# Attention stage of a three-part block on eight cores: another order of the exponentials, one small operation fewer, small sums moved

## The chip, the cores and the metric

The kernel runs on the 8 cores of one Trainium2 chip. Each core works on its own part of the rows and exchanges nothing with the others. The metric is the device time in microseconds (us) of the slowest core.

## What is computed

The reference is a residual block of three parts. Around the change only the middle one matters (`T = 1024` keys, `D = 128`, `THRESH = 0.01`):

```python
x = x + 0.5 * _L0_ffn_ref(_layernorm(x), w1, b1, w2, b2, wr, br)
x = x + _L0_attn_ref(_layernorm(x), W)
x = x + 0.5 * _L0_ffn_ref(_layernorm(x), w1, b1, w2, b2, wr, br)

# _L0_attn_ref(x, W)
probs = softmax(x @ x.T / sqrt(D))
vacuum_mask = probs < THRESH
vac_sum = where(vacuum_mask, probs, 0.0).sum(-1, keepdims=True)
casimir = broadcast(vac_sum, (B, T, D)) @ W.T
sparse_probs = where(vacuum_mask, 0.0, probs)
sparse_probs = sparse_probs / (sparse_probs.sum(-1, keepdims=True) + 1e-09)
return sparse_probs @ x + casimir * 0.01
```

The feed-forward part routes each row to the best 2 of 4 experts (gates by a softmax over the two logits). Since `vac_sum` is one number for each row, `casimir` is that number times the row sums of `W`.

## The kernel before

A core owns 256 rows (two row tiles of 128, q = 0 and 1) out of a batch of 1024. It computes the first feed-forward part for all 1024 rows (they are the keys), then attention and the second feed-forward part for its own 256 rows. There is no scheduler: each engine has its own instruction list, written out by hand in the order in which it is to run, and semaphores hold them together. An engine runs its list in order.

The attention stage lies between the last residual of the first feed-forward part and the first up-projection of the second (`own_ups(0)`, line 662). Its steps:

- The keys come in three parts `c` of `PARTS`: 0 has four key tiles (512 keys), 1 and END (= 2) have two each (256 keys). TensorE transposes the normalised rows (`normed_T`, L559), ScalarE copies them to `aT` (`aT_copy`, L688).
- `scores(c, q)` (L569) is one matrix product for row tile q and key part c. TensorE takes them by `SCORE_ORDER`: (0,0), (0,1), (1,0), (END,0), (1,1), (END,1).
- `exp(c, q)` on ScalarE (L773) writes `expS` and, with a second instruction that reads the accumulator, the sum `Z_part`. `EXP_ORDER` (L321) turns "exp (c, q) is done" into a semaphore count and has to agree with the order of ScalarE's list (lines 824 to 831).
- VectorE adds the parts: `early_sum(q)` (L1140) takes parts 0 and 1, `threshold(q)` (L1146) adds END and multiplies by 0.01. `keep(q, i)` (L1153) then zeroes what lies below the threshold and sums what stays, over the pieces of `PIECES`: three for q = 0 (256, 256 and 512 keys), two for q = 1 (512 and 512).
- TensorE transposes the kept values (`kept_T`, L576), ScalarE copies them to `keptT` (`keptT_copy`, L688), TensorE multiplies them by the normalised rows (`attend`, L586). Between the scores and the first `kept_T` it runs `keep_warm(WARM_FOR_MASK)`, products of a zero tile that nobody reads (L593), and two more of them before `attend(0, 0)`.
- VectorE's small sums on 128x1 columns: `full_sum(q)` gives `Z` and `inv_Z` (L1160, L1162), `kept_sums(q)` gives `kept_sum`, `vac`, `den`, `vac_share`, `inv_den` (L1168 to L1176). `attention_vacuum(q)` (L1181) adds the dropped share times the row sums of `W` to `X`, `attention_out(q)` (L1188) adds the attended rows.
- `own_norm_start(q)` takes mean and variance of the new rows (L919, L924), GpSimd raises the variance to the power -1/2 (L878), `normalise` (L930) makes `ffn_normed`, `x_T` (L500) transposes it, VectorE copies it for q = 0 (`first_own_copy`, L936), and `own_ups(0)` (L427) starts.

Of the kernel before, what the change touches and what calls it, by code (L numbers as in the profile page):

```python
# [7 lines left out]
ALU = mybir.AluOpType  # L8
# [3 lines left out]
P = 128  # L12
# [8 lines left out]
OT = 2  # L21
# [13 lines left out]
def build(nc, data, out):  # L35

    E, H, D, NT = 4, 4 * P, P, 8
# [34 lines left out]
    NPART = len(PARTS)  # L72
    END = NPART - 1
# [13 lines left out]
    PIECES = [[(0, N // 4), (N // 4, N // 2), (N // 2, N)], [(0, N // 2), (N // 2, N)]]  # L87
# [5 lines left out]
    ADDS_OF_FIRST = 4  # L93


    WARM_FOR_MASK, WARM_FOR_COPY = 5, 2

    OWN_EARLY = 3
    OWN_AHEAD = 2
# [26 lines left out]
    with ExitStack() as ctx:  # L126
        def sb(name, shape, dt=F32):
            return ctx.enter_context(nc.sbuf_tensor(name, shape, dt))
# [9 lines left out]
        def sem(name):  # L138
            return ctx.enter_context(nc.semaphore(name))

        X = sb("X", [P, NT, D])
# [14 lines left out]
        before = sb("before", [P, E, E])  # L156
        neg_mean_rstd = sb("neg_mean_rstd", [P, OT])
        c_exp, c_sum, y_shift = sb("c_exp", [P, E]), sb("c_sum", [P, 1]), sb("y_shift", [P, E])
        w_sum_all = sb("w_sum_all", [P, D])
        warm = sb("warm", [P, GW], F32R)  # L160
        table_warm, exp_warm = sb("table_warm", [P, 1]), sb("exp_warm", [P, 1])

# [6 lines left out]
        class Norm:  # L169
# [30 lines left out]
        expS, kept = sb("expS", [P, OT, N]), sb("kept", [P, OT, N])  # L200
        keptT = sb("keptT", [P, OT, N])
        Z_part, kept_part = sb("Z_part", [P, OT, NPART]), sb("kept_part", [P, OT, NPART])
        Z_early, Z, Z_thresh, kept_sum, inv_Z, vac, vac_share, den, inv_den = (
            sb(n, [P, OT]) for n in ("Z_early", "Z", "Z_thresh", "kept_sum", "inv_Z", "vac", "vac_share", "den", "inv_den"))

        h_ps = ctx.enter_context(nc.psum_tensor("h_ps", [P, NBUF, GW], F32))
        y_ps = ctx.enter_context(nc.psum_tensor("y_ps", [P, YBUF, GW], F32))
# [16 lines left out]
        gelu_b1_done, const_ps, c_step, w_sum_ps, w_sum_done = (  # L224
            sem(n) for n in ("gelu_b1_done", "const_ps", "c_step", "w_sum_ps", "w_sum_done"))
# [15 lines left out]
        att_small = [sem(f"att_small{q}") for q in range(OT)]  # L241
# [5 lines left out]
        def keys(c):  # L247

            return slice(PARTS[c][0] * P, (PARTS[c][0] + PARTS[c][1]) * P)
# [61 lines left out]
        def att_ps(q):  # L311

            return (y_ps[:, 2, :], prep_ps[:])[q][:, 0:D]

        def scores_at(c, q):

            bank = (y_ps[:, 0, :], prep_ps[:])[q] if c == END else h_ps[:, OT * q + c, :]
            return bank[:, 0:PARTS[c][1] * P]

        SCORE_ORDER = [(0, q) for q in range(OT)] + [(c, q) for q in range(OT) for c in range(1, NPART)]  # L320
        EXP_ORDER = [(0, 0), (0, 1), (1, 0), (END, 0), (1, 1), (END, 1)]  # L321

        def scored(c, q):

            return SCORE_ORDER.index((c, q)) + 1

        def exp_count(c, q):

            return EXP_ORDER.index((c, q)) + 1

        def piece_count(q, i):

            return len(PIECES[0]) * q + i + 1

        def piece_ps(q, i):
            u = piece_count(q, i) - 1
            first, end = PIECES[q][i]
            return (h_ps[:, u, :] if u < NBUF else y_ps[:, 1, :])[:, 0:end - first]
# [347 lines left out]
        def _(act):  # L686
            def copy(dst, src):
                return nc.scalar.activation(dst, src, ACT.Copy)  # L688
# [5 lines left out]
            def load_gelu_table():  # L694

                act.wait_ge(ones_done, 1)
                nc.scalar.activation(table_warm[:], ones[:, 0:1], ACT.Gelu)
# [69 lines left out]
            def aT_copy(c):  # L767
                act.wait_ge(aT_ps, c + 1)
                copy(aT[:, keys(c)], aT_ps_of(c)).then_inc(aT_done, 1)

            def exp(c, q):
                act.wait_ge(score_ps, scored(c, q))
                nc.scalar.activation(expS[:, q, keys(c)], scores_at(c, q), ACT.Exp, scale=SCALE,  # L773
                                     accum_out=Z_part[:, q, c:c + 1]).then_inc(exp_done, 1)

            def keptT_copy(q, i):
                act.wait_ge(keptT_ps, piece_count(q, i))
                first, end = PIECES[q][i]
                copy(keptT[:, q, first:end], piece_ps(q, i)).then_inc(keptT_done, 1)
# [43 lines left out]
            normalise_part1()  # L823
            exp(0, 0)
            aT_copy(1)
            exp(0, 1)
            aT_copy(END)
            exp(1, 0)
            exp(END, 0)
            exp(1, 1)  # L830
            exp(END, 1)
            for q in range(OT):
                for i in range(len(PIECES[q])):
                    keptT_copy(q, i)
            load_gelu_table()
            for u in range(OWN_AHEAD):
                early_gelu(FFN1_UNITS + u, 0)
# [76 lines left out]
        def _(dve):  # L914
            ve = nc.vector
# [216 lines left out]

            def W_row_sum_copy():
                dve.wait_ge(w_sum_ps, 1)
                ve.tensor_scalar(w_sum_all[:], y_ps[:, 2, 0:D], 0.01, None, ALU.mult).then_inc(w_sum_done, 1)

            def early_sum(q):

# [4 lines left out]
            def threshold(q):  # L1143
                dve.wait_ge(z_early_done, q + 1)
                dve.wait_ge(exp_done, exp_count(END, q))
                ve.tensor_scalar(Z_thresh[:, q:q + 1], Z_part[:, q, END:END + 1], Z_early[:, q:q + 1], THRESH, ALU.add,  # L1146
                                 ALU.mult).then_inc(thresh_done, 1)

            def keep(q, i):
                if i == 0:  # L1150
                    dve.wait_ge(thresh_done, q + 1)
                first, end = PIECES[q][i]
                ve.scalar_tensor_tensor(out=kept[:, q, first:end], in0=expS[:, q, first:end], scalar=Z_thresh[:, q:q + 1],  # L1153
                                        in1=expS[:, q, first:end], op0=ALU.is_ge, op1=ALU.mult,
                                        accum_out=kept_part[:, q, i:i + 1]).then_inc(kept_done, 1)

            def full_sum(q):

                one = slice(q, q + 1)
                ve.tensor_tensor(Z[:, one], Z_part[:, q, END:END + 1], Z_early[:, one], ALU.add).then_inc(att_small[q], 1)  # L1160
                dve.wait_ge(att_small[q], 1)
                ve.reciprocal(inv_Z[:, one], Z[:, one]).then_inc(att_small[q], 1)  # L1162

            def kept_sums(q):

                one = slice(q, q + 1)
                dve.wait_ge(kept_done, piece_count(q, len(PIECES[q]) - 1))
                ve.tensor_reduce(kept_sum[:, one], kept_part[:, q, 0:len(PIECES[q])], AX.X, ALU.add).then_inc(att_small[q], 1)  # L1168
                dve.wait_ge(att_small[q], 3)
                ve.tensor_tensor(vac[:, one], Z[:, one], kept_sum[:, one], ALU.subtract).then_inc(att_small[q], 1)  # L1170
                ve.scalar_tensor_tensor(out=den[:, one], in0=Z[:, one], scalar=SUM_EPS, in1=kept_sum[:, one],
                                        op0=ALU.mult, op1=ALU.add).then_inc(att_small[q], 1)
                dve.wait_ge(att_small[q], 4)
                ve.tensor_tensor(vac_share[:, one], vac[:, one], inv_Z[:, one], ALU.mult).then_inc(att_small[q], 1)
                dve.wait_ge(att_small[q], 5)
                ve.reciprocal(inv_den[:, one], den[:, one]).then_inc(att_small[q], 1)  # L1176

            def attention_vacuum(q):
                dve.wait_ge(w_sum_done, 1)
                dve.wait_ge(att_small[q], 6)  # L1180
                ve.scalar_tensor_tensor(out=X[:, q, :], in0=w_sum_all[:], scalar=vac_share[:, q:q + 1], in1=X[:, q, :],  # L1181
                                        op0=ALU.mult, op1=ALU.add).then_inc(att_vac, 1)

            def attention_out(q):
                dve.wait_ge(att_vac, q + 1)
                dve.wait_ge(att_small[q], 7)
                dve.wait_ge(att_ps_done, q + 1)
                ve.scalar_tensor_tensor(out=X[:, q, :], in0=att_ps(q), scalar=inv_den[:, q:q + 1], in1=X[:, q, :],  # L1188
                                        op0=ALU.mult, op1=ALU.add).then_inc(att_out, 1)

            def own_norm_start(q):

                dve.wait_ge(att_out, q + 1)
                norm_stats(ffn_norm, q, 1)
                norm_var(ffn_norm, q, 1, NT + q)
# [33 lines left out]
            for u in range(FFN1_UNITS):  # L1229
# [23 lines left out]
                if u in (18, 19, 21, 22):  # L1253
                    i = (18, 19, 21, 22).index(u)
# [45 lines left out]
            keep(0, 1)  # L1300
            early_sum(1)
            keep(0, 2)
            threshold(1)
            full_sum(0)
            keep(1, 0)
            kept_sums(0)
            attention_vacuum(0)
            keep(1, 1)
            full_sum(1)
            attention_out(0)  # L1310
            own_norm_start(0)
            kept_sums(1)
            normalise(ffn_norm, ffn_normed, OWN_PART + 1, 0, 1)
            attention_vacuum(1)
# [61 lines left out]
```

## Time and profile before

| | |
|---|---|
| median of 3 runs | 91.12 us (91.01 to 91.2) |
| the profiled execution's own time | 92.05 us |
| span of its slowest core (core 5) | 90.3 us |
| spans of the other cores | 88.5 to 89.3 us |
| PE busy / weight loads / DVE / ACT / POOL | 84.5 / 71.8 / 65.9 / 58.8 / 20.6 us |

The span runs from a core's first to its last instruction; the execution's own time has the start and the end around it as well. PE is TensorE's matrix products, PEld its weight loads (which overlap them), DVE VectorE, ACT ScalarE, POOL GpSimd. A busy PE is not PE at its peak: products are pipelined, and one that waits for its result to leave the array counts as busy.

### The profile page before, as it was taken

Reading aid. Unit: us, or ns where it says so; the run is one execution under the profiler, and the core shown is the slowest. Engines: PE = TensorE matmul, PEld = TensorE weight load, DVE = VectorE, ACT = ScalarE, POOL = GpSimd, SP = SyncE. Lnnn points to the kernel's source line nnn. Section 1 sums busy time; section 2 is a strip of 40 time slices with the busy share of each in tenths; the row PEclk is TensorE's granted clock in tenths of the full one; section 3 lists DMA queues with packets and bytes.
Section 4 is the critical chain, followed back from the end, with each engine's and each line's share of the span. In section 5 each row is a group of like instructions: output and inputs, shape, how many; then the busy total and the mean of one; then the engine's idle time right before and its main releaser. Section 6 shows DMA issues by size and latency. Waiting matters only on the chain.

```text
span 90.3 us, 1511 instructions; the slowest of 8 cores (88.5 to 90.3 us)
## 1 busy us (share of the span) xinstructions
PE 84.5 (94%) x498; PEld 71.8 (80%) x498; DVE 65.9 (73%) x225; ACT 58.8 (65%) x127; POOL 20.6 (23%) x33
## 2 busy tenths in 40 slices
PE   3999769999999999999999999999999999999990
PEld 3769568866878887877888899995679979999980
DVE  2375057979999898799998978998289871894241
ACT  0733299886979769696868664846875557839210
POOL 5060054280000068583241002207000201000000
PEclk9999999999999999999999999999999999999999
DMA  0979670004720004720000000000000000000001
GB/s 10 269 182 239 193 267 37 0 1 61 305 116 4 0 0 65 305 102 0 0 0 7 0 0 0 0 0 0 0 0 11 0 0 0 0 7 0 0 0 58
DMA packets 2719, 5.05 MB, mean 56 GB/s; under 512 B 536, under 2 KB 1432, under 8 KB 2456
## 3 DMA queue, kind: packets, MB, share of 16 engines
q1 hardware_dynamic: 2136, 4.56, 17.6%
q10 hardware_dynamic: 576, 0.41, 1.5%
q8 instruction: 4, 0.07, 0.3%
q14 instruction: 3, 0.02, 0.1%
HBM read 4.80 MB, written 0.16 MB: 55 GB/s over the span
## 4 chain that ended last, share of the span: by engine, by line
PE 74%; DMA 11%; DVE 7%; ACT 3%; SPq 1%; issue 1%
DMA w_raw<-data 11%; PE h_ps L413 9%; PE h_ps L407 8%; PE h_ps L410 8%; PE y_ps L448 8%; PE y_ps L487 7%; PE y_ps L489 6%; PE y_ps L488 6%; PE y_ps L484 4%; PE h_ps L427 3%; PE y_ps L586 2%; PE h_ps L576 2%; PE prep_ps L586 2%; DVE X L1108 2%; ACT expS L773 1%; DVE aN L930 1%
## 5 line engine op out<-in xcount | busy, mean ns | idle before, releaser
L1046 DVE TENSOR_TENSOR h_lo<-h_ps,h_hi 128x512 fp32r<-128x512 f32 x24 | 16.4, 684 | 2.2 <-ACT h_ps L711 1.9
L707 ACT ACTIVATE h_hi<-h_ps,w_in_sb 128x512 fp32r<-128x512 f32 x19 | 13.1, 691 | 6.0 <-PE h_ps L413 5.6
L711 ACT ACTIVATE h_ps<-h_ps,w_in_sb 128x512 f32<-128x512 f32 x24 | 15.8, 659 | 0.8 <-PE h_ps L413 0.8
L407 PE MATMUL h_ps<-xT_hi,w_hi 128*128 128x512 f32 (+1 forms) x40 | 14.8, 371 | 0.0
L413 PE MATMUL h_ps<-xT_lo,w_hi 128*128 128x512 f32 (+1 forms) x40 | 14.3, 356 | 0.0
L711 ACT ACTIVATE h_full<-h_ps,w_in_sb 128x256 f32<-128x256 f32 x26 | 10.5, 474 | 5.4 <-PE h_ps L413 5.4
L410 PE MATMUL h_ps<-xT_hi,w_lo 128*128 128x512 f32 (+1 forms) x40 | 13.9, 348 | 0.0
L448 PE MATMUL y_ps<-w_raw,h_full 128*128 128x128 f32 x88 | 11.0, 276 | 0.0
L448 PEld LDWEIGHTS y_ps<-w_raw,h_full 128*128 128x128 f32 x88 | 10.4, 192 | 0.1
L487 PE MATMUL y_ps<-h_hi,w_lo 128*128 128x512 f32 x24 | 9.9, 412 | 0.2 <-issue 0.2
L489 PE MATMUL y_ps<-h_hi,w_hi 128*128 128x512 f32 x24 | 9.5, 395 | 0.0
L488 PE MATMUL y_ps<-h_lo,w_hi 128*128 128x512 f32 x24 | 9.5, 395 | 0.0
L413 PEld LDWEIGHTS h_ps<-xT_lo,w_hi 128*128 128x128 f32 x40 | 7.5, 188 | 1.8 <-DVE xT_lo L951 0.7
L407 PEld LDWEIGHTS h_ps<-xT_hi,w_hi 128*128 128x128 f32 x40 | 7.5, 188 | 1.6 <-ACT xT_hi L688 0.4
L410 PEld LDWEIGHTS h_ps<-xT_hi,w_lo 128*128 128x128 f32 x40 | 7.5, 188 | 1.2
L860 POOL TENSOR_TENSOR w_lo<-w_in_sb,w_hi 128x512 fp32r<-128x512 f32 x3 | 3.9, 1285 | 18.5 <-DVE y_sum L1060 12.5
L878 POOL TENSOR_TENSOR ffn_rstd<-ffn_mean_var,neg_half 128x2 f32<-128x2 f32 (+2 forms) x5 | 3.7, 734 | 15.0 <-DVE ffn_mean_var L924 15.0
L598 PE MATMUL h_ps<-warm 128*128 128x512 f32 x13 | 5.3, 577 | 1.5 <-DVE warm L1197 1.5
L1108 DVE SCALAR_TENSOR_TENSOR X<-y_ps,row_gates,X 128x128 f32<-128x128 f32 x11 | 3.4, 344 | 4.0 <-PE y_ps L448 3.8
L865 POOL TENSOR_TENSOR w_lo<-w_raw,w_hi 128x512 fp32r<-128x512 f32 x4 | 5.1, 1290 | 2.9 <-DVE ffn_normed L930 2.5
L878 POOL TENSOR_TENSOR att_rstd<-att_mean_var,neg_half 128x1 f32<-128x1 f32 (+2 forms) x4 | 2.8, 705 | 12.3 <-DVE att_mean_var L924 12.3
L487 PEld LDWEIGHTS y_ps<-h_hi,w_lo 128*128 128x128 f32 x24 | 4.5, 188 | 1.3 <-issue 0.6
(159 smaller groups left out, 166.9 us busy)
## 6 DMA issues: line engine op xcount, KB each, us to landing
gate_all<-gate_dram SPq DMA_DIRECT2D x2, 1024.0 KB, 5.2
w_raw<-data SPq DMA_DIRECT2D x4, 256.0 KB, 10.3
w_in_sb<-data SPq DMA_DIRECT2D x3, 256.0 KB, 10.5
X<-data SPq DMA_DIRECT2D x2, 128.0 KB, 3.1
X<-data SPq DMA_DIRECT2D x1, 256.0 KB, 10.0
w_in_sb<-data ACTq DMA_DIRECT2D x1, 136.0 KB, 3.6
w_in_sb<-data ACTq DMA_DIRECT2D x1, 128.0 KB, 3.1
const_in<-data ACTq DMA_DIRECT2D x1, 70.0 KB, 9.7
```

The lines of the kernel that those rows point to most:

```text
L407: mm(ps, hi, hi_x, start=True, stop=False)
L410: mm(ps, lo, hi_x, start=False, stop=False)
L413: last = mm(ps, hi, lo_x, start=False, stop=True)
L448: last = mm(rows_ps(share, t), h_full[:, u % NBUF, i * n + t * P:i * n + (t + 1) * P], w2_raw[:, k, :], start=(k % HT == 0 and (t == 0 or ...
L487: mm(ps, w2_lo[:, k, :], hi, start=start, stop=False)
L488: mm(ps, w2_hi[:, k, :], lo, start=False, stop=False)
L489: last = mm(ps, w2_hi[:, k, :], hi, start=False, stop=stop)
L598: mm(h_ps[:, NBUF - 1, :], warm[:, 0:P], warm[:], start=True, stop=True)
L707: nc.scalar.activation(h_hi[:, b, cols], h_ps[:, b, cols], ACT.Gelu, bias=b1_col[:, k:k + 1])
L711: last = nc.scalar.activation(full[:, b, cols], h_ps[:, b, cols], ACT.Gelu, bias=b1_col[:, k:k + 1])
L878: gp.tensor_tensor(norm.rstd[:, t], norm.mean_var[:, t, 1], neg_half[:, t], ALU.pow).then_inc(norm.rstd_done, 1)
L1046: ve.tensor_tensor(h_lo[:, b, :], h_ps[:, b, :], h_hi[:, b, :], ALU.subtract).then_inc(h_lo_done, 1)
```

## The change

The exponentials of row tile 0 all come ahead of those of row tile 1, on ScalarE and in `EXP_ORDER`; both small copies to `aT` come behind the first exponential; the copy of the first kept piece stands between the last two exponentials. TensorE's list differs only in two instead of five products of the zero tile. On VectorE `vac` and `vac_share` become one operation, `kept_sum * inv_Z - 1`, which is the dropped share with its sign turned (the row sums of `W` carry the minus sign instead); `full_sum(0)` comes ahead of `threshold(1)`, and `full_sum(1)` comes behind `own_norm_start(0)`. The semaphore counts of the small sums follow.

```diff
-    WARM_FOR_MASK, WARM_FOR_COPY = 5, 2
+    WARM_FOR_MASK, WARM_FOR_COPY = 2, 2
...
-        EXP_ORDER = [(0, 0), (0, 1), (1, 0), (END, 0), (1, 1), (END, 1)]
+        EXP_ORDER = [(c, q) for q in range(OT) for c in range(NPART)]
...
             exp(0, 0)
             aT_copy(1)
-            exp(0, 1)
             aT_copy(END)
             exp(1, 0)
             exp(END, 0)
+            exp(0, 1)
             exp(1, 1)
+            keptT_copy(0, 0)
             exp(END, 1)
-            for q in range(OT):
-                for i in range(len(PIECES[q])):
-                    keptT_copy(q, i)
+            keptT_copy(0, 1)
+            keptT_copy(0, 2)
+            for i in range(len(PIECES[1])):
+                keptT_copy(1, i)
...
-                ve.tensor_scalar(w_sum_all[:], y_ps[:, 2, 0:D], 0.01, None, ALU.mult).then_inc(w_sum_done, 1)
+                ve.tensor_scalar(neg_w_sum[:], y_ps[:, 2, 0:D], -0.01, None, ALU.mult).then_inc(w_sum_done, 1)
...
                 dve.wait_ge(att_small[q], 3)
-                ve.tensor_tensor(vac[:, one], Z[:, one], kept_sum[:, one], ALU.subtract).then_inc(att_small[q], 1)
+                ve.tensor_scalar(neg_vac_share[:, one], kept_sum[:, one], inv_Z[:, one], 1.0, ALU.mult,
+                                 ALU.subtract).then_inc(att_small[q], 1)
                 ve.scalar_tensor_tensor(out=den[:, one], in0=Z[:, one], scalar=SUM_EPS, in1=kept_sum[:, one],
                                         op0=ALU.mult, op1=ALU.add).then_inc(att_small[q], 1)
-                dve.wait_ge(att_small[q], 4)
-                ve.tensor_tensor(vac_share[:, one], vac[:, one], inv_Z[:, one], ALU.mult).then_inc(att_small[q], 1)
                 dve.wait_ge(att_small[q], 5)
                 ve.reciprocal(inv_den[:, one], den[:, one]).then_inc(att_small[q], 1)

             def attention_vacuum(q):
                 dve.wait_ge(w_sum_done, 1)
-                dve.wait_ge(att_small[q], 6)
-                ve.scalar_tensor_tensor(out=X[:, q, :], in0=w_sum_all[:], scalar=vac_share[:, q:q + 1], in1=X[:, q, :],
+                dve.wait_ge(att_small[q], 4)
+                ve.scalar_tensor_tensor(out=X[:, q, :], in0=neg_w_sum[:], scalar=neg_vac_share[:, q:q + 1], in1=X[:, q, :],
                                         op0=ALU.mult, op1=ALU.add).then_inc(att_vac, 1)
...
             keep(0, 2)
+            full_sum(0)
             threshold(1)
-            full_sum(0)
             keep(1, 0)
             kept_sums(0)
             attention_vacuum(0)
             keep(1, 1)
-            full_sum(1)
             attention_out(0)
             own_norm_start(0)
+            full_sum(1)
             kept_sums(1)
```

ScalarE, from the normalised rows to the last copy of kept values: one piece of the difference. L773 are the exponentials (128x512 is key part 0, 128x256 parts 1 and END), `aT` and `keptT` the two kinds of copies.

```order
 L764 ACTIVATE aN<-X,neg_mean_rstd,att_rstd 128x128 x2
 L773 ACTIVATE expS,Z_part<-h_ps 128x512
-L688 ACTIVATE aT<-y_ps 128x256
-L773 ACTIVATE expS,Z_part<-h_ps 128x512
-L688 ACTIVATE aT<-y_ps 128x256
+L688 ACTIVATE aT<-y_ps 128x256 x2
 L773 ACTIVATE expS,Z_part<-h_ps 128x256
 L773 ACTIVATE expS,Z_part<-y_ps 128x256
+L773 ACTIVATE expS,Z_part<-h_ps 128x512
 L773 ACTIVATE expS,Z_part<-h_ps 128x256
+L688 ACTIVATE keptT<-h_ps 128x256
 L773 ACTIVATE expS,Z_part<-prep_ps 128x256
```

The 512-wide exponential of row tile 1 has moved behind the two 256-wide ones of row tile 0, and a copy to `keptT` has come in front of the very last exponential.

VectorE before, from the last mask of row tile 0 to the mean and variance of the new rows:

```order
L1153 SCALAR_TENSOR_TENSOR kept,kept_part<-expS,Z_thresh 128x512
L1146 TENSOR_SCALAR Z_thresh<-Z_part,Z_early 128x1
L1160 TENSOR_TENSOR Z<-Z_part,Z_early 128x1
L1162 RECIPROCAL inv_Z<-Z 128x1
L1153 SCALAR_TENSOR_TENSOR kept,kept_part<-expS,Z_thresh 128x512
...
L1153 SCALAR_TENSOR_TENSOR kept,kept_part<-expS,Z_thresh 128x512
L1160 TENSOR_TENSOR Z<-Z_part,Z_early 128x1
L1162 RECIPROCAL inv_Z<-Z 128x1
L1188 SCALAR_TENSOR_TENSOR X<-y_ps,inv_den,X 128x128
L919 BN_STATS ffn_stats<-X 128x6
L924 BN_AGGR ffn_mean_var<-ffn_stats 128x2
```

And now (line numbers are two higher, from L1182 on one):

```order
L1155 SCALAR_TENSOR_TENSOR kept,kept_part<-expS,Z_thresh 128x512
L1162 TENSOR_TENSOR Z<-Z_part,Z_early 128x1
L1164 RECIPROCAL inv_Z<-Z 128x1
L1148 TENSOR_SCALAR Z_thresh<-Z_part,Z_early 128x1
L1155 SCALAR_TENSOR_TENSOR kept,kept_part<-expS,Z_thresh 128x512
...
L1155 SCALAR_TENSOR_TENSOR kept,kept_part<-expS,Z_thresh 128x512
L1189 SCALAR_TENSOR_TENSOR X<-y_ps,inv_den,X 128x128
L921 BN_STATS ffn_stats<-X 128x6
L926 BN_AGGR ffn_mean_var<-ffn_stats 128x2
L1162 TENSOR_TENSOR Z<-Z_part,Z_early 128x1
L1164 RECIPROCAL inv_Z<-Z 128x1
```

The threshold of row tile 1 now stands right ahead of the mask that reads it, and `Z` and `inv_Z` of row tile 1 have gone from in front of `attention_out(0)` to behind mean and variance, where five more small operations became four.

## Rows read from the trace of the kernel before

**Rows 1.** The page's head, and its chain that ended last by engine.

```profile
span 90.3 us, 1511 instructions; the slowest of 8 cores (88.5 to 90.3 us)
...
PE 74%; DMA 11%; DVE 7%; ACT 3%; SPq 1%; issue 1%
```

**Rows 2.** Timeline of ScalarE, 63.2 to 67.9: start, duration, instruction, idle before and releaser.

```profile
63.22 0.39 ACT L688 ACTIVATE aT<-y_ps 128x256 f32<-128x256 f32 x1
63.50 0.59 ACT L773 ACTIVATE expS<-h_ps 128x512 f32<-128x512 f32 x1
...
64.07 0.39 ACT L688 ACTIVATE aT<-y_ps 128x256 f32<-128x256 f32 x1
64.40 0.38 ACT L773 ACTIVATE expS<-h_ps 128x256 f32<-128x256 f32 x1
...
65.25 0.38 ACT L773 ACTIVATE expS<-y_ps 128x256 f32<-128x256 f32 x1 [0.38 <-PE y_ps L569]
...
65.68 0.38 ACT L773 ACTIVATE expS<-h_ps 128x256 f32<-128x256 f32 x1
...
67.10 0.79 ACT L688 ACTIVATE keptT<-h_ps 128x256 f32<-128x256 f32 x2 [0.52 <-PE h_ps L576]
```

**Rows 3.** Timeline of TensorE, 63.2 to 71.1.

```profile
63.25 0.38 PE L559 MATMUL y_ps<-ident,aN 128*128 128x128 f32 x2
...
64.51 0.70 PE L569 MATMUL y_ps<-aT 128*128 128x256 f32 x2 [0.15 <-ACT aT L688]
...
68.97 0.60 PE L576 MATMUL h_ps<-ident,kept 128*128 128x128 f32 x4
69.41 1.13 PE L586 MATMUL y_ps<-aN,keptT 128*128 128x128 f32 x8
70.41 0.66 PE L576 MATMUL y_ps<-ident,kept 128*128 128x128 f32 x4
```

**Rows 4.** Timeline of VectorE, 65.8 to 72.6.

```profile
65.83 0.21 DVE L1146 TENSOR_SCALAR Z_thresh<-Z_part,Z_early 128x1 f32<-128x1 f32 x1 [0.77 <-ACT expS L773]
66.08 0.48 DVE L1153 SCALAR_TENSOR_TENSOR kept<-expS,Z_thresh 128x256 f32<-128x256 f32 x1
...
68.03 0.73 DVE L1153 SCALAR_TENSOR_TENSOR kept<-expS,Z_thresh 128x512 f32<-128x512 f32 x1
...
68.95 0.15 DVE L1171 SCALAR_TENSOR_TENSOR den<-Z,kept_sum 128x1 f32<-128x1 f32 x1
69.06 0.16 DVE L1174 TENSOR_TENSOR vac_share<-vac,inv_Z 128x1 f32<-128x1 f32 x1
69.14 0.15 DVE L1176 RECIPROCAL inv_den<-den 128x1 f32<-128x1 f32 x1
69.33 0.35 DVE L1181 SCALAR_TENSOR_TENSOR X<-w_sum_all,vac_share,X 128x128 f32<-128x128 f32 x1
69.60 0.75 DVE L1153 SCALAR_TENSOR_TENSOR kept<-expS,Z_thresh 128x512 f32<-128x512 f32 x1
...
70.67 0.35 DVE L1188 SCALAR_TENSOR_TENSOR X<-y_ps,inv_den,X 128x128 f32<-128x128 f32 x1
...
71.38 0.20 DVE L924 BATCH_NORM_AGGREGATE ffn_mean_var<-ffn_stats 128x2 f32<-128x9 f32 x1
71.92 0.16 DVE L1176 RECIPROCAL inv_den<-den 128x1 f32<-128x1 f32 x1
72.25 0.35 DVE L930 TENSOR_SCALAR ffn_normed<-X,ffn_mean_var,ffn_rstd 128x128 f32<-128x128 f32 x1 [0.17 <-POOL ffn_rstd L878]
```

**Rows 5.** The chain of waits around the scores: start, time counted for it, what.

```profile
65.21 0.43 PE h_ps L569 x2
...
66.07 0.59 PE y_ps L593 x5
```

**Rows 6.** TensorE's first products (timeline).

```profile
1.46 3.78 PE L598 MATMUL h_ps<-warm 128*128 128x512 f32 x8 [1.46 <-DVE warm L1197]
```

**Rows 7.** Windows: stretch, length, busy and count by engine, granted clock, DMA, GB/s.

```profile
66.00:68.00 2.00, 2.00 (x16) 1.59 (x15) 1.93 (x11) 1.35 (x6) 0.00 (x0) 1.00 0.01 4
```

More of the change, by code:

```diff
@@ L158, in build @@
         c_exp, c_sum, y_shift = sb("c_exp", [P, E]), sb("c_sum", [P, 1]), sb("y_shift", [P, E])
-        w_sum_all = sb("w_sum_all", [P, D])
+        neg_w_sum = sb("neg_w_sum", [P, D])
         warm = sb("warm", [P, GW], F32R)
@@ L202, in build @@
         Z_part, kept_part = sb("Z_part", [P, OT, NPART]), sb("kept_part", [P, OT, NPART])
-        Z_early, Z, Z_thresh, kept_sum, inv_Z, vac, vac_share, den, inv_den = (
-            sb(n, [P, OT]) for n in ("Z_early", "Z", "Z_thresh", "kept_sum", "inv_Z", "vac", "vac_share", "den", "inv_den"))
+        Z_early, Z, Z_thresh, kept_sum, inv_Z, neg_vac_share, den, inv_den = (
+            sb(n, [P, OT]) for n in ("Z_early", "Z", "Z_thresh", "kept_sum", "inv_Z", "neg_vac_share", "den", "inv_den"))
         h_ps = ctx.enter_context(nc.psum_tensor("h_ps", [P, NBUF, GW], F32))
@@ L1185, in attention_out @@
                 dve.wait_ge(att_vac, q + 1)
-                dve.wait_ge(att_small[q], 7)
+                dve.wait_ge(att_small[q], 6)
                 dve.wait_ge(att_ps_done, q + 1)
```

## The prediction

> **What bounds the kernel now.** I read the page's chain of waits first: TensorE holds 74% of it [rows 1]. Then the timelines of ScalarE, TensorE and VectorE through the attention stage, for the change touches nothing else. Three things are to be seen there.
>
> First, ScalarE waits once among its exponentials: that of the END scores of row tile 0 starts at 65.25 after 0.38 us idle, released by the scores [rows 2]. These start at 64.51, released by the second small copy to `aT`, which ran from 64.07 to 64.46 because the 512-wide exponential of row tile 1 (from 63.50) stood ahead of it [rows 2, 3].
>
> Second, this exponential decides everything behind it. `threshold(0)` starts 0.58 after it, at 65.83, the first mask at 66.08, the copy of the first kept values at 67.10 [rows 2, 4]. I call the start of `threshold(0)` t.
>
> Third, the path out of the stage: `attend(0, 2)` ends at 69.41 + 1.13 = 70.54, `attention_out(0)` starts at 70.67, the aggregate of mean and variance at 71.38, and `normalise` at 72.25, released by GpSimd [rows 3, 4]. I count the gain at `normalise` and carry it to the end: the transpose, the copy and `own_ups(0)` hang on it, and behind them the code is the same, so all of it moves alike. TensorE's last pieces before it have to keep up, too.
>
> **The change part by part.** The sum is made against the profiled execution, 92.05 us with a span of 90.3 [rows 1]; the median of the runs is 91.12, and I carry the difference over to it.
>
> *The second small copy comes earlier.* It now waits for the transposes of the END rows, not for an exponential. They run from 63.25 for 0.38 [rows 3], and the next engine needs a few hundredths, so the copy may start at 63.65 instead of 64.07 and ends at 64.04. The scores (1,0) need the first small copy only, so they and their exponential, at 64.40, stay. The scores (END,0) ended at 64.51 + 0.70 = 65.21, 0.04 ahead of their exponential; by the same 0.04 those of (1,0) end at 64.36. With `aT` ready, (END,0) follows at once: two products behind others add 0.43 to the chain [rows 5], so it ends at 64.79 instead of 65.21. And ScalarE's step for one 256 wide is 65.68 - 65.25 = 0.43 [rows 2], so (END,0) starts at 64.83. **t comes 0.42 earlier, at 65.41.** Bounds: 0.15, if only the idle time marked on TensorE goes [rows 3], and 0.43, ScalarE's own limit. I take 0.42, since each of its parts is a row.
>
> *The masks of row tile 0* follow t: the first at 65.66, the copy of the first kept values at 66.68. The 512-wide exponential of row tile 1 starts at 64.83 + 0.43 = 65.26 and lasts about as long as its row, 0.59; the one behind it is done by 66.4. Its first reader on VectorE, `early_sum(1)`, stands behind two masks of 0.4 and comes at 66.47, so this move hides.
>
> *The copy in front of the last exponential* costs something. It starts at 66.68 and holds ScalarE for 63.50 - 63.22 = 0.28 [rows 2], so the last exponential starts at 66.96 instead of 65.68 + 0.43 = 66.11, and `threshold(1)` 0.58 later, at 67.54. VectorE would be there at 67.49, with `Z` and `inv_Z` of row tile 0 now filling the gap. The mask behind a threshold starts 0.25 later [rows 4]: `keep(1, 0)` at 67.79 instead of 68.03. **Of 0.42 us, 0.24 arrive at this mask**; the rest goes into a wait for the threshold, where before other work stood.
>
> *TensorE meanwhile.* `kept_T(1, 0)` started at 68.97, some 0.2 behind the end of its mask (68.03 + 0.73). Now the mask ends at 68.52, the transposes start at 68.57 and `attend(0, 2)` at 69.01, 0.40 earlier. So `attention_out(0)` starts at 70.27 instead of 70.67. Nothing else holds it: `Z` and `inv_Z` of row tile 1 are gone from there.
>
> *One operation fewer.* In row tile 0 `inv_den` has as many ahead of it as before, and stays. The vacuum sum no longer waits for `vac_share` and may start 0.08 behind `inv_den` instead of 69.33 - 69.14 = 0.19 [rows 4]: worth 0 to 0.11; I take 0.08, the step between operations that don't wait for each other. `keep(1, 1)` then starts at 67.79 + 1.57 - 0.08 = 69.28 and ends at 70.03, so `kept_T(1, 1)` starts at 70.08, not at 70.41 [rows 3]. From there to `x_T` are 4 transposes and 14 products; the 8 products of `attend(0, 2)` took 1.00 (69.41 to 70.41), so 18 take at most 2.2, and TensorE is there at 72.2 or 72.3. The rows that `x_T` transposes come at about the same time (below). It costs nothing here, but 0.1 is the bound.
>
> *Six small operations behind the aggregate* instead of five. The last of the five started at 71.92, 0.54 behind it. `Z` and `inv_Z` come ahead: 0.19 for a start behind an operation that it reads (68.95 to 69.14), 0.08 behind one that it doesn't (69.06 to 69.14) [rows 4]. With one operation fewer behind `kept_sum` the last still waits for `den`, so nothing is saved: it starts at 0.54 + 0.27 = 0.81, and `normalise` can start at 0.89. GpSimd's result came 72.25 - 71.38 = 0.87 behind the aggregate. **0.02 lost**; the cover of 0.25 (72.00 to 72.25) is gone. Bounds: nothing, and 0.15, if each of the six took its 0.15 in full.
>
> The Trainium skill has a rule that speaks against this placement: "VectorE: DVE Perf Modes", section "The DRAIN you can't avoid", says that the next operation does not start until the pipeline is empty and that a semaphore between two costs nothing extra. By it the six would cost the upper bound, and the forecast would be 90.87. The rows speak against it, with starts 0.08 apart for operations of 0.16.
>
> *Three products of the zero tile fewer.* Five count 0.59 and ended at 66.66, where the chain goes on to the transposes [rows 5]. Now the scores end at 65.65 and the transposes come at 66.24: five would just fit, two leave some 0.35 idle. I cost this at nothing.
>
> **Sum:** `normalise` starts at 70.27 + 0.71 + 0.89 = 71.87 instead of 72.25, 0.38 earlier. 92.05 - 0.38 = 91.67 for such an execution; from the median, 91.12 - 0.38 = **90.74 us**.
>
> **The rivals.** *Over half the gain is lost on the way* (0.17): the END rows' transposes end later than their row says, or the last exponential starts later than 66.96. What is late there goes straight to `keep(1, 0)`, and with 0.23 the gain is 0.15: 90.97. For it: VectorE and TensorE stand within 0.05 us of each other at three places of my working. Against: every distance is a row.
>
> *The small sums take their whole time* (0.10): with 0.12 + 6 x 0.15 = 1.02 from the aggregate to `normalise`, 0.15 are lost instead of 0.02, and 0.25 are left: 90.87. This is what the page named above would make of it. For it: nothing in the rows starts closer than 0.19 to an operation that it reads.
>
> *Slower, by the copy in ScalarE's list* (0.06). If the second small copy gains nothing, t stays at 65.83. The last exponential then waits behind the first kept copy and starts at 67.10 + 0.28 = 67.38, `threshold(1)` at 67.96, `keep(1, 0)` at 68.21 instead of 68.03: 0.18 lost, with 0.02 at the small sums 0.20, and up to 0.1 if the second kept copy, now behind that exponential, holds `attend(0, 1)`: 91.42 at most, 91.32 without it. It decides from where t gains less than 0.18. Against it: the 0.38 us idle on ScalarE has no other cause in the rows.
>
> *Nothing changes* (0.09): the gain ends at a wait that I take as free, at `kept_T(1, 1)` or at the last products ahead of `x_T`: 91.12.
>
> *TensorE's clock* (0.02). The first eight products, 512 wide, took 3.78 us, 0.47 each [rows 6], where five 256 wide count 0.59, so 0.24 for such a width [rows 5]. The granted clock reads 1.00 in this stage, which is the level of 2.4 GHz [rows 7]. If the shorter filling brought back the speed of the start, the 5.6 us from 66.6 to 72.2 would take up to twice as long: about 96. Against: 0.35 idle is little beside the gaps that TensorE has before the scores.
>
> **How the numbers follow.** The forecast itself, a gain of 0.26 to 0.45, has 0.56. A measurement of this kernel tells about 0.2%, 0.18 us, from no change. Faster are the forecast, the rival of the small sums, and two fifths of the half gain: 0.73. The rest of the half gain and no change make 0.19, slower are 0.08. Below, the best bound is 0.43 at t, with 0.05 more if `attention_out(0)` follows its products closer than 70.67 - 70.54, and 0.1 of scatter in the median (91.01 to 91.2): 90.54. Above, the half gain and the same scatter reach 91.07.
>
> **What would show it.** In the profile after: the exponential of the END scores without idle time; `keep(1, 0)` 2.13 behind the first mask instead of 1.95; `threshold(1)` released by ScalarE; 0.89 from the aggregate to `normalise`, with little or no idle time there; from the exponential (1,0) at 64.40 to `normalise` 7.47 instead of 7.85. Wrong would be a distance from that exponential to t of 1.43 as before (1.01 is right), an `attend(0, 2)` that doesn't follow `kept_T(1, 0)` directly, `x_T` waiting for TensorE, or a granted clock below 1.00.

## The result and the profile after

The median after the change is 91.03 us (90.41 to 92.39, 22 runs) beside 91.16 us (91.0 to 92.03, 22 runs) before; two of the 22 runs after fell in the chip's slower state, and the ratio, unlike the median, leaves them out. The ratio is 0.9964, with a 95% interval of 0.9946 to 0.9981: 0.36% or about 0.33 us less time, and at least 0.17 us. The times of single runs scatter by more than the gain. The cores reach the attention stage at different times: exponential (0,0) starts between 60.78 and 62.54 in the trace before and between 60.69 and 61.65 after. These distances are there already at the first down-projection of the first feed-forward part (L484), which starts between 10.33 and 11.97 in the trace before; on core 5, the last, TensorE had waited 1.34 for the transfer of `w_raw` there. Inside the stage the traces repeat to some 0.02 us on all eight cores. So beside the ratio I use one length, which I call **S: from the start of exponential (0,0) to the first product of `own_ups(0)`**. Before, by the timeline of the slowest core:

```profile
62.54 0.57 ACT L773 ACTIVATE expS<-h_ps 128x512 f32<-128x512 f32 x1
...
73.36 1.60 PE L427 MATMUL h_ps<-own_xT,w_in_sb 128*128 128x128 f32 x12 [0.16 <-DVE own_xT L936]
```

S is 73.36 - 62.54 = 10.82, and 10.81 to 10.83 on the eight cores. After the change, ScalarE's timeline of the slowest core (here core 7, span 89.0 us):

```profile
61.65 0.57 ACT L773 ACTIVATE expS<-h_ps 128x512 f32<-128x512 f32 x1
...
62.33 0.83 ACT L688 ACTIVATE aT<-y_ps 128x256 f32<-128x256 f32 x2
63.50 0.38 ACT L773 ACTIVATE expS<-h_ps 128x256 f32<-128x256 f32 x1 [0.34 <-PE h_ps L569]
...
63.95 0.38 ACT L773 ACTIVATE expS<-y_ps 128x256 f32<-128x256 f32 x1
...
64.89 0.39 ACT L773 ACTIVATE expS<-h_ps 128x256 f32<-128x256 f32 x1
...
65.80 0.39 ACT L688 ACTIVATE keptT<-h_ps 128x256 f32<-128x256 f32 x1 [0.43 <-PE h_ps L576]
66.08 0.38 ACT L773 ACTIVATE expS<-prep_ps 128x256 f32<-128x256 f32 x1
```

The exponential of the END scores (63.95) follows the one before it without a marked wait; before, it had waited 0.38 [rows 2]. ScalarE now waits one place earlier, for the scores (1,0). Another wait is new: the copy at 65.80 waits 0.43 for TensorE, and the last exponential, which needs nothing more, stands behind it until 66.08.

TensorE's timeline, the places of [rows 3] and the first product of `own_ups(0)`:

```profile
62.77 0.70 PE L569 MATMUL h_ps<-aT 128*128 128x256 f32 x2
63.30 0.60 PE L569 MATMUL y_ps<-aT 128*128 128x256 f32 x2
...
65.32 0.84 PE L576 MATMUL h_ps<-ident,kept 128*128 128x128 f32 x4 [0.32 <-DVE kept L1155]
...
67.72 0.66 PE L576 MATMUL h_ps<-ident,kept 128*128 128x128 f32 x4
68.21 1.06 PE L586 MATMUL y_ps<-aN,keptT 128*128 128x128 f32 x8
69.24 0.66 PE L576 MATMUL y_ps<-ident,kept 128*128 128x128 f32 x4
...
72.13 1.05 PE L427 MATMUL h_ps<-own_xT,w_in_sb 128*128 128x128 f32 x7 [0.16 <-DVE own_xT L938]
```

The END scores (63.30) start right behind the scores (1,0), where they had waited for the second small copy. S is 72.13 - 61.65 = 10.48, on every core: **0.34 us shorter**. The 0.33 of the ratio, with its interval of 0.17 to 0.49, agrees with this as the whole gain. VectorE's timeline, beside [rows 4]:

```profile
64.53 0.21 DVE L1148 TENSOR_SCALAR Z_thresh<-Z_part,Z_early 128x1 f32<-128x1 f32 x1 [0.35 <-ACT expS L773]
64.78 0.48 DVE L1155 SCALAR_TENSOR_TENSOR kept<-expS,Z_thresh 128x256 f32<-128x256 f32 x1
...
66.33 0.16 DVE L1162 TENSOR_TENSOR Z<-Z_part,Z_early 128x1 f32<-128x1 f32 x1
66.53 0.16 DVE L1164 RECIPROCAL inv_Z<-Z 128x1 f32<-128x1 f32 x1
66.65 0.21 DVE L1148 TENSOR_SCALAR Z_thresh<-Z_part,Z_early 128x1 f32<-128x1 f32 x1
66.90 0.75 DVE L1155 SCALAR_TENSOR_TENSOR kept<-expS,Z_thresh 128x512 f32<-128x512 f32 x1
...
67.77 0.21 DVE L1172 TENSOR_SCALAR neg_vac_share<-kept_sum,inv_Z 128x1 f32<-128x1 f32 x1
67.90 0.15 DVE L1174 SCALAR_TENSOR_TENSOR den<-Z,kept_sum 128x1 f32<-128x1 f32 x1
...
68.43 0.74 DVE L1155 SCALAR_TENSOR_TENSOR kept<-expS,Z_thresh 128x512 f32<-128x512 f32 x1
...
69.40 0.35 DVE L1189 SCALAR_TENSOR_TENSOR X<-y_ps,inv_den,X 128x128 f32<-128x128 f32 x1 [0.22 <-PE y_ps L586]
...
70.12 0.20 DVE L926 BATCH_NORM_AGGREGATE ffn_mean_var<-ffn_stats 128x2 f32<-128x9 f32 x1
70.23 0.12 DVE L1162 TENSOR_TENSOR Z<-Z_part,Z_early 128x1 f32<-128x1 f32 x1
...
70.95 0.17 DVE L1177 RECIPROCAL inv_den<-den 128x1 f32<-128x1 f32 x1
71.03 0.33 DVE L932 TENSOR_SCALAR ffn_normed<-X,ffn_mean_var,ffn_rstd 128x128 f32<-128x128 f32 x1
```

The same places as distances from the start of exponential (0,0), before and after, with what the prediction gave for after (its times less 62.54):

| | before | predicted | after |
|---|---|---|---|
| `threshold(0)` | 3.29 | 2.87 | 2.88 |
| first mask | 3.54 | 3.12 | 3.13 |
| first copy of kept values | 4.56 | 4.14 | 4.15 |
| last exponential | 3.57 | 4.42 | 4.43 |
| `threshold(1)` | 5.10 | 5.00 | 5.00 |
| `keep(1, 0)` | 5.49 | 5.25 | 5.25 |
| `attend(0, 2)` | 6.87 | 6.47 | 6.56 |
| `keep(1, 1)` | 7.06 | 6.74 | 6.78 |
| `kept_T(1, 1)` | 7.87 | 7.54 | 7.59 |
| `attention_out(0)` | 8.13 | 7.73 | 7.75 |
| `normalise` | 9.71 | 9.33 | 9.38 |
| `own_ups(0)` | 10.82 | 10.44 | 10.48 |

### The profile page after: what moved, and what is told of

Same layout as the page of the kernel before. It is cut to its first block, busy times and chain, and to the rows that moved or that the text cites. A ratio compares the mean times of both kernels' runs of the same rounds, so it can differ in the third digit from the quotient of the medians.

```text
span 89.0 us, 1503 instructions; the slowest of 8 cores (88.1 to 89.0 us)
## 1 busy us (share of the span) xinstructions
PE 83.7 (94%) x495; PEld 71.2 (80%) x495; DVE 65.8 (74%) x223; ACT 58.5 (66%) x127; POOL 20.4 (23%) x33
## 3 DMA queue, kind: packets, MB, share of 16 engines
q1 hardware_dynamic: 2136, 4.56, 16.8%
## 4 chain that ended last, share of the span: by engine, by line
PE 87%; DMA 5%; DVE 2%; ACT 1%; issue 1%; SPq 0%; DVEq 0%
PE y_ps L448 11%; PE h_ps L413 10%; PE h_ps L407 10%; PE h_ps L410 10%; PE y_ps L487 7%; PE y_ps L489 6%; PE y_ps L488 6%; DMA X<-data 5%; PE y_ps L484 4%; PE h_ps L427 3%; PE h_ps L569 3%; PE y_ps L586 2%; PE h_ps L576 2%; PE prep_ps L586 2%; PE prep_ps L500 1%; ACT expS L773 1%
```

## The experiments

All distances are from the start of exponential (0,0), read from the timelines of the slowest core as above; S was the same on all eight cores to 0.02 or less. The kernels of experiments 1 to 4 were timed in several rounds, and their ratio to the kernel before is given. Those of 5 to 12 ran once each, with the profile, so there the lengths in the trace are the evidence.

**1. ScalarE's order alone.** The kernel before with `EXP_ORDER` and ScalarE's list of the change:

```diff
             exp(0, 0)
             aT_copy(1)
-            exp(0, 1)
             aT_copy(END)
             exp(1, 0)
             exp(END, 0)
+            exp(0, 1)
             exp(1, 1)
+            keptT_copy(0, 0)
             exp(END, 1)
```

> The kernel before with the new order of ScalarE alone. I measure S, from the start of exponential (0,0) to the first product of own_ups(0): 10.82 us before, 10.48 after the change. Theory (VectorE's moves belong to the gain): threshold(0) comes at 2.88 behind the exponential as after the change, threshold(1) waits for ScalarE until 5.01, but Z and inv_Z then stand between it and keep(1,0), which comes at 5.40 (before 5.49, after 5.25); S is 10.62 to 10.70. Rival (the exponentials are the whole gain): keep(1,0) at 5.25 and S 10.50. Time: 0.15 us or 0.2% below the kernel before by the theory, 0.35% below by the rival.

Measured: `threshold(0)` at 2.88 and `threshold(1)` at 5.01 as expected, but `keep(1, 0)` at 5.68, later than in the kernel before, and S 10.91. Ratio 1.0017 (0.9985 to 1.0049). The theory had S shorter than before, at 10.62 to 10.70, and S is longer: I had 0.39 from the threshold to the mask, and it was 0.67. VectorE's timeline of this kernel shows where:

```profile
66.51 0.21 DVE L1148 TENSOR_SCALAR Z_thresh<-Z_part,Z_early 128x1 f32<-128x1 f32 x1 [0.24 <-ACT expS L773]
66.91 0.16 DVE L1162 TENSOR_TENSOR Z<-Z_part,Z_early 128x1 f32<-128x1 f32 x1 [0.19 <-issue]
67.10 0.16 DVE L1164 RECIPROCAL inv_Z<-Z 128x1 f32<-128x1 f32 x1
67.18 0.73 DVE L1155 SCALAR_TENSOR_TENSOR kept<-expS,Z_thresh 128x512 f32<-128x512 f32 x1
```

Behind a threshold that had waited for ScalarE, `Z` started 0.40 later, though it waits for nothing; 0.19 of it are idle. Behind one that had not waited it had started 0.12 later (67.64 and 67.76 in the trace before). In the trace half of the change alone makes the stage 0.09 longer; the ratio tells no difference.

**2. VectorE's part alone.** The change with ScalarE's order, `EXP_ORDER` and the five products of the zero tile as before. Against the kernel before this leaves the saved operation (its lines stand under experiment 9) and:

```diff
             keep(0, 2)
+            full_sum(0)
             threshold(1)
-            full_sum(0)
...
             keep(1, 1)
-            full_sum(1)
             attention_out(0)
             own_norm_start(0)
+            full_sum(1)
```

> The change with ScalarE's order and the five products of the zero tile as before, so VectorE's moves and the saved operation alone. Theory: S 10.80 to 10.86, no gain; keep(1,0) comes 2.12 behind the first mask instead of 1.95, because the threshold stands right ahead of it, and what the saved operation and the moved sums bring is eaten by that. Rival (the saved operation and the moved sums bring something by themselves): S 10.70 to 10.75. Time: ratio 0.999 to 1.001 by the theory.

Measured: first mask at 3.54, `keep(1, 0)` at 5.62, so 2.08 behind it instead of 1.95; S 10.85, ratio 1.0012 (0.9984 to 1.004). No gain by itself. Neither half of the change brings anything alone: S is 0.09 and 0.03 longer, and together 0.34 shorter.

**3. One line of ScalarE's list.** The kernel before with the second small copy ahead of the 512-wide exponential:

```diff
             exp(0, 0)
             aT_copy(1)
+            aT_copy(END)
             exp(0, 1)
-            aT_copy(END)
             exp(1, 0)
```

> The kernel before with one line moved: the copy of the END keys ahead of exponential (0,1), all else as it was. Theory (what held the END scores was the late copy, the 512-wide exponential costs the rest): exponential (END,0) starts 2.42 behind (0,0), threshold(0) at 3.00 instead of 3.29, the rest of the stage follows, S is 10.53. Rival (only the reordered exponentials help): threshold(0) at 3.29, S 10.82. Time: 0.3% below the kernel before by the theory.

Measured: exponential (END,0) at 2.35, `threshold(0)` at 2.94, `keep(1, 0)` at 5.13, S 10.47 (10.45 to 10.47). The timed ratio is 0.998 (0.9951 to 1.0009), which holds both the 0.3% of the expectation and no change; it is the trace that shows the gain:

```profile
62.22 0.83 ACT L688 ACTIVATE aT<-y_ps 128x256 f32<-128x256 f32 x2
62.94 0.59 ACT L773 ACTIVATE expS<-h_ps 128x512 f32<-128x512 f32 x1
...
63.51 0.39 ACT L773 ACTIVATE expS<-h_ps 128x256 f32<-128x256 f32 x1
...
63.87 0.39 ACT L773 ACTIVATE expS<-y_ps 128x256 f32<-128x256 f32 x1
...
71.99 1.60 PE L427 MATMUL h_ps<-own_xT,w_in_sb 128*128 128x128 f32 x12 [0.16 <-DVE own_xT L936]
```

S fell by 0.35, as much as by the whole change, and 0.06 more than expected: the two 256-wide exponentials start 0.36 apart here, not 0.43, and (END,0) 0.07 earlier for it. So the 512-wide exponential may stay in front (here at 62.94). What held the END scores was the copy behind it.

**4. A version by the theory.** The change with these lists:

```diff
             exp(1, 1)
-            keptT_copy(0, 0)
             exp(END, 1)
+            keptT_copy(0, 0)
...
-            full_sum(0)
             threshold(1)
+            full_sum(0)
...
+            full_sum(1)
             attention_out(0)
             own_norm_start(0)
-            full_sum(1)
```

> The change, but the first kept copy behind the last exponential, threshold(1) ahead of Z and inv_Z of row tile 0, and those of row tile 1 ahead of attention_out(0). Theory: the last exponential ends before the first kept copy can start, so the copy isn't delayed (4.15 behind exponential (0,0) as after the change); keep(1,0) comes 1.95 behind the first mask instead of 2.12; TensorE then binds and passes on some 0.05; normalise comes 0.87 behind the aggregate instead of 0.91. S is 10.39 to 10.43. Rival (the copy in front of the last exponential is needed): the copy and S come 0.1 to 0.2 later, S 10.58. Time: 0.4 to 0.5% below the kernel before by the theory.

Measured: the copy at 4.15, `keep(1, 0)` at 5.08 (1.96 behind the first mask), `normalise` 0.86 behind the aggregate, S 10.40 to 10.41, ratio **0.9951** (0.9923 to 0.9978). ScalarE's timeline of this kernel:

```profile
64.76 0.38 ACT L773 ACTIVATE expS<-h_ps 128x256 f32<-128x256 f32 x1
...
65.11 0.39 ACT L773 ACTIVATE expS<-prep_ps 128x256 f32<-128x256 f32 x1
65.38 0.22 ACT L773 ACTIVATION_READ_ACCUMULATOR expS<-prep_ps 128x1 f32 x1
65.67 0.79 ACT L688 ACTIVATE keptT<-h_ps 128x256 f32<-128x256 f32 x2
```

The last exponential is done, sum and all, at 65.60, before the first kept copy can start. In front of it the copy had nothing to win. In the trace this version is 0.08 faster than the change; the timed intervals of the two overlap.

**5. The first kept copy behind the last exponential, nothing else,** in the change:

> The change with the first kept copy behind the last exponential. S is the stage from the start of exponential (0,0) to the first product of own_ups(0), 10.48 in the change. Theory: the copy still starts at 4.15, threshold(1) is no longer released by ScalarE but by VectorE's own pace, and since Z, inv_Z and the threshold stand in a row keep(1,0) gains only 0.04: 2.08 behind the first mask. S 10.44 to 10.48. Rival (the wait in ScalarE's list costs the 0.17): keep(1,0) at 1.95 and S 10.40 or less.

```diff
             exp(1, 1)
-            keptT_copy(0, 0)
             exp(END, 1)
+            keptT_copy(0, 0)
```

Measured: copy at 4.15, `threshold(1)` at 4.96, `keep(1, 0)` at 5.21 (2.08 behind the first mask), S 10.44. With `Z` and `inv_Z` ahead of the threshold VectorE's own pace is nearly as late as ScalarE's release: of the 0.17 that `keep(1, 0)` loses in the change, 0.13 stay without the copy. The two edits hide each other.

**6. `full_sum(1)` back ahead of `attention_out(0)`,** in the change:

```diff
             keep(1, 1)
+            full_sum(1)
             attention_out(0)
             own_norm_start(0)
-            full_sum(1)
```

> The change with Z and inv_Z of row tile 1 back ahead of attention_out(0). Theory: VectorE idles 0.22 there, so attention_out(0) moves by 0.03 at most; normalise comes 0.87 behind the aggregate instead of 0.91. S 10.44 to 10.48. Rival (the move of the sums is a gain): attention_out(0) 0.1 later, S 10.55.

Measured: `attention_out(0)` at 7.77 instead of 7.75, aggregate at 8.48, `normalise` at 9.33 (0.85 behind it), S 10.44. The small sums fit into the 0.22 that VectorE idles ahead of `attention_out(0)`; where the change puts them they cost 0.04.

**7. and 8. The products of the zero tile,** five or none at all in the change:

```diff
-    WARM_FOR_MASK, WARM_FOR_COPY = 2, 2
+    WARM_FOR_MASK, WARM_FOR_COPY = 5, 2
```

> The change with five instead of two products of the zero tile. Theory: they end just before the first mask does; S 10.46 to 10.51. Rival (they would stand in the way): the first transposes and S 0.05 or more later.

```diff
-    WARM_FOR_MASK, WARM_FOR_COPY = 2, 2
+    WARM_FOR_MASK, WARM_FOR_COPY = 0, 0
```

> The change without any product of the zero tile, ahead of the first transposes and ahead of attend(0,0). Theory: granted clock 1.00 and S 10.46 to 10.50, the products do nothing here. Rival (idle time slows TensorE): the first transposes' copy later by 0.05 or more, or a clock below 1.00 and S above 10.6.

Measured: S 10.48 with five and 10.48 with none, the first kept copy at 4.16 and 4.15. TensorE's timeline and its windows without any:

```profile
65.25 0.85 PE L576 MATMUL h_ps<-ident,kept 128*128 128x128 f32 x4 [0.55 <-DVE kept L1155]
```

```profile
64.00:66.00 2.00, 1.45 (x8) 0.67 (x6) 1.61 (x8) 1.56 (x7) 0.00 (x0) 1.00 0.01 4
66.00:68.00 2.00, 1.94 (x16) 1.76 (x16) 1.86 (x10) 1.35 (x5) 0.00 (x0) 1.00 0.04 8
```

TensorE idles 0.55 ahead of the first transposes, the granted clock stays at 1.00 (the level of 2.4 GHz), and nothing is slower. In this stage the zero products do nothing for its length.

**9. The saved operation alone,** in the kernel before: `vac` and `vac_share` as one operation, with the semaphore counts that go with it.

```diff
-                ve.tensor_tensor(vac[:, one], Z[:, one], kept_sum[:, one], ALU.subtract).then_inc(att_small[q], 1)
+                ve.tensor_scalar(neg_vac_share[:, one], kept_sum[:, one], inv_Z[:, one], 1.0, ALU.mult,
+                                 ALU.subtract).then_inc(att_small[q], 1)
...
-                ve.tensor_tensor(vac_share[:, one], vac[:, one], inv_Z[:, one], ALU.mult).then_inc(att_small[q], 1)
```

> The kernel before with one thing of the change alone: vac and vac_share as one operation. S is the stage from the start of exponential (0,0) to the first product of own_ups(0), 10.82 before. Theory (the end of the stage hangs on attention_out(0) by way of attend(0,2), which doesn't depend on this operation): keep(1,1) comes 1.50 behind keep(1,0) instead of 1.57, S stays at 10.80 to 10.83. Rival (it passes on through the second mask): S 10.75.

Measured: `keep(1, 1)` 1.51 behind `keep(1, 0)` instead of 1.57, `attention_out(0)` at 8.14, S 10.82, as before. The operation is saved where nobody waits.

**10. Two edits of the change.** ScalarE's order as in experiment 1, and `full_sum(0)` ahead of `threshold(1)`:

```diff
             keep(0, 2)
+            full_sum(0)
             threshold(1)
-            full_sum(0)
```

> ScalarE's new order together with full_sum(0) ahead of threshold(1), without the saved operation and without the move of full_sum(1). In the run with ScalarE's new order alone Z started 0.40 behind a threshold that had waited, where it starts 0.12 behind one that hadn't, and keep(1,0) came at 5.68. Theory (Z and inv_Z in the shadow of the wait are what makes the new order pay): keep(1,0) at 5.25, S 10.46 to 10.52. Rival (the saved operation or the late sums are needed too): S above 10.6.

Measured: `keep(1, 0)` at 5.26, S 10.49 to 10.51. These two edits carry 0.31 of the 0.34; the one line of experiment 3 carries as much without them.

**11. The exponentials of row tile 0 in front, the copies of kept values where they were,** VectorE as before:

```diff
             exp(0, 0)
             aT_copy(1)
-            exp(0, 1)
             aT_copy(END)
             exp(1, 0)
             exp(END, 0)
+            exp(0, 1)
             exp(1, 1)
             exp(END, 1)
```

> The kernel before with the exponentials of row tile 0 in front and all copies of kept values behind the last exponential; VectorE as before. Theory (the pause behind the threshold comes from its wait for ScalarE, and the copy in front of the last exponential is the only cause of that wait): threshold(1) at 4.68, Z 0.12 behind it, keep(1,0) at 5.08, S 10.40 to 10.44. Rival (the order of the exponentials itself makes VectorE wait): threshold(1) at 4.9 or later, S 10.6.

Measured: `threshold(1)` at 4.69, `keep(1, 0)` at 5.08, S 10.41 to 10.43. VectorE's timeline:

```profile
66.19 0.21 DVE L1146 TENSOR_SCALAR Z_thresh<-Z_part,Z_early 128x1 f32<-128x1 f32 x1
66.31 0.15 DVE L1160 TENSOR_TENSOR Z<-Z_part,Z_early 128x1 f32<-128x1 f32 x1
```

No wait, and no pause: `Z` 0.12 behind the threshold. This is the first experiment without its one copy, and S falls from 10.91 to 10.41. Its one time was 90.61 us, beside 91.08 of the kernel before.

**12. Whose pause is it?** The first experiment with a memset of a 128x1 tile that nobody reads between `threshold(1)` and `Z`:

```diff
             threshold(1)
+            ve.memset(probe[:], 0.0)
             full_sum(0)
```

> ScalarE's new order alone, as in the run in which Z started 0.40 behind the threshold that had waited, with one more operation between the two: a memset of a 128x1 tile that nobody reads and that waits for nothing. S was 10.91 there. Theory (the pause befalls whatever operation without a wait comes next behind one that waited): the memset starts 0.40 behind the threshold, Z some 0.08 later at 0.48, S 10.95 to 11.00. Rival (the pause belongs to Z, and has to do with what Z reads): the memset starts 0.12 or less behind the threshold, Z still 0.40 behind it, S 10.91.

Measured, VectorE's timeline:

```profile
66.31 0.21 DVE L1149 TENSOR_SCALAR Z_thresh<-Z_part,Z_early 128x1 f32<-128x1 f32 x1 [0.24 <-ACT expS L774]
66.75 0.06 DVE L1307 MEMSET probe<- 128x1 f32 x1 [0.22 <-issue]
66.75 0.16 DVE L1163 TENSOR_TENSOR Z<-Z_part,Z_early 128x1 f32<-128x1 f32 x1
```

The memset starts 0.44 behind the threshold, and `Z` with it, not 0.08 later as expected. S is 10.95. The pause is not `Z`'s own: it befell the memset that came next behind the operation that had waited.

## Why the prediction was right, and where its steps were off

- **The cause.** The second small copy held the END scores: t was to come 0.42 earlier and came 0.41 earlier. Experiment 3 shows it by itself: with one line moved S is 10.47, all that the change brings. That the exponentials of row tile 0 stand in front was not needed for it; the whole order without the copy in between gives 10.41 (experiment 11).
- **The cost of the copy in front of the last exponential.** 0.18 of the 0.42 were to be lost at `keep(1, 0)`: 2.13 behind the first mask was forecast, 2.12 measured. `threshold(1)` was to be released by ScalarE. Its row has no wait marked, but with the copy out of the way it came at 4.96 instead of 5.00 (experiment 5), so ScalarE did hold it, for 0.04. Experiments 5 and 11 show that the copy had nothing to buy. What the prediction did not have is how much dearer the same wait would be without the move of `full_sum(0)`: it treated that move as filling a gap, and it is what saves the change from being a loss in this stage (experiments 1 and 10).
- **TensorE meanwhile.** `attend(0, 2)` was to start 0.40 earlier and started 0.31 earlier, the largest miss: its transposes `kept_T(1, 0)` came 0.82 behind their mask's start, not 0.78, and took 0.49, not 0.44. `attention_out(0)` came 0.38 earlier all the same (forecast 0.40), 1.19 behind the start of `attend(0, 2)`, where it had been 1.26. That 0.07 came back there stands in no term of the prediction; it was luck.
- **One operation fewer.** Taken at 0.08, measured 0.04 (1.57 and 1.53 between the two masks). The vacuum sum starts 0.08 behind `inv_den` instead of 0.19, as forecast, but `inv_den` did not stay: the new operation lasts 0.21, `den` starts 0.13 behind it, not 0.08, and `inv_den` comes 0.50 behind `kept_sum` instead of 0.45. The step had no effect on S, in the prediction or in experiment 9.
- **Six small operations.** Forecast 0.89 from the aggregate to `normalise`, measured 0.91. So 0.04 are lost instead of 0.02. The steps missed by more than their sum: `Z` to `inv_Z` took 0.15 where 0.19 was taken, `kept_sum` to the share 0.18 (0.14 to `vac` before), the share to `den` 0.13 (0.08 before). The rival of the small sums needed 1.02 there and is out. Its argument, that nothing starts closer than 0.19 to an operation that it reads, held for the rows shown, not for the trace: `vac` at 71.64 started 0.14 behind `kept_sum`.
- **The rule behind that rival.** The Trainium skill, "VectorE: DVE Perf Modes", section "The DRAIN you can't avoid", gives the 1.02 only as the prediction took it; the same section goes on that a next operation that is not held starts earlier. The trace agrees with this second part: six operations of 0.12 to 0.21 start within 0.72 of each other, `inv_Z` and `kept_sum` 0.08 apart.
- **The zero products** cost nothing and bring nothing; the rival of the clock is out, even with none of them.
- **The rival on the other side** needed t to gain less than 0.18, and t gained 0.41. A loss could come another way, though: experiment 1 made the stage longer than before with t at its full gain, by the pause that no row of the trace before showed.
- **The sum.** 0.38 forecast, 0.34 in the trace, 0.33 by the ratio. The 0.04 are the terms above: 0.02 at `attention_out(0)` and 0.02 behind the aggregate. The median after, 91.03, lies 0.29 above the forecast of 90.74 and near the upper end of its range, and the two medians differ by only 0.13; it is the ratio and the trace that bear the size out (0.9964 of 91.12 are 90.79).

## What to carry to other kernels

Ask of every instruction in an in-order list what it makes wait, not only what it waits for: here a copy of 0.39 us behind an exponential that could have waited set the start of the whole stage. Never place an instruction that waits ahead of one that is ready and that another engine needs, unless the first one's result is the more urgent; and where such a wait can't be avoided, put the small work ahead of it rather than behind. Test edits that came together alone as well as together: two halves that each bring nothing can make a gain, and one line can hold as much as all of them.

## What the runs showed of the hardware

- The first VectorE operation behind one that had waited on ScalarE started 0.40 and 0.44 us after it, with 0.19 and 0.22 marked as issue, where the same pair without a wait stood 0.12 apart (experiments 1, 12 and 11). It did so on all eight cores, within 0.02. A mask that reads the threshold's result, and so waits for it, started only 0.25 behind a threshold that had waited.
- Not every wait is followed by this pause. In the trace of experiment 1 `normalise` waited 0.18 for GpSimd, and the vacuum sum of row tile 1 started 0.26 behind it; in the change, where `normalise` had not waited, it was 0.24 (71.03 and 71.27):

```profile
71.29 0.34 DVE L932 TENSOR_SCALAR ffn_normed<-X,ffn_mean_var,ffn_rstd 128x128 f32<-128x128 f32 x1 [0.18 <-POOL ffn_rstd L880]
71.55 0.34 DVE L1183 SCALAR_TENSOR_TENSOR X<-w_sum_all,vac_share,X 128x128 f32<-128x128 f32 x1
```

  Like the mask, the vacuum sum has semaphore waits of its own in the list; `Z` and the memset have none. These are few cases, and why an operation that waits for nothing comes later than one that does, the runs leave open.
- Two 256-wide exponentials started 0.35 or 0.36 apart when their inputs lay ready (experiments 4 and 3), and 0.43 in the trace before, where the prediction had taken 0.43 for ScalarE's own limit. There it was TensorE's pace: the scores (END,0) ended at 65.21 and the next ones 0.43 later [rows 5], and each exponential started 0.04 behind its scores.
- With TensorE idle for 0.55 us ahead of the first transposes the granted clock stayed at 1.00 and S at 10.48 (experiment 8).
